# A two-layer gated cross-attention and expert kernel: six staging buffers in the opening and another way to build the routing lists

## What was changed

In the opening, three more buffers that are not yet in use serve as staging, so that six pieces can be on the way; all of the first batch's context is requested ahead of the constants. ScalarE and VectorE convert three context pieces ahead of the weight product and three pieces ahead of the queries; the low parts that GpSimd wrote move to VectorE. The back keys and back row of batch 0 come after the second tile's scores instead of the first's. In layer 1 the routed rows are turned ahead of the next batch's queries.

In the routing, TensorE adds up the marks of the earlier tiles itself, in one matmul per tile, and the place no longer waits for the sums on VectorE. A table is made by eight operations with a scalar per token, one per expert, which put the token number in the table; the multiplication by it goes. The matmuls of two tiles, or of all four for the last batch, gather in one bank, and one addition takes them to the lists.

```diff
slots = Ring(list(enumerate(own_stage)))
+
+        slots_0 = Ring(list(enumerate([*own_stage, xn.rearrange("p t d -> p (t d)")[:, 0:STAGE],
+                                       *(v.rearrange("p a c -> p (a c)") for v in (att[0].cv[:, :, :], att[0].vb[:, :, :]))])))
         slots_1 = Ring(list(enumerate([*own_stage, *att[1].stage])))
         slots_m = [Ring(list(enumerate([*own_stage, *exp[i].stage]))) for i in range(2)]
...
             if kind == "w":
-                return ("a", "d") if n[0] == 0 and n[1] in (0, 1) else ("d", "d") if n[0] else ("d", "p")
+                return ("a", "d") if n[0] == 0 and n[1] in (0, 1) else ("d", "d")
             if kind in ("cc", "cr"):
                 if n[1] == 0:
-                    return ("d", "d") if n[0] else ("a", "pd"[n[-1] % 2])
+                    return ("d", "d") if n[0] else ("a", "d")
                 return ("a", "p" if kind == "cr" and n[2] % 2 == 0 else "d") if n[0] else ("a", "d")
...
-            q.e.tensor_scalar(chosen_of(b), rank[:, :, :], float(TOP[layer]), None, ALU.is_lt).then_inc(*route_dve.mark())
+            q.e.tensor_scalar(chosen_of(b), rank[:, :, :], float(TOP[layer]), None, ALU.is_lt).then_inc(
+                *route_dve.mark(("chosen", layer, b)))
+
+        def vector_earlier(q, layer, b):
             if b == 0:
-                q.e.memset(earlier[:, 0, :], 0.0).then_inc(*route_dve.mark())
-            for i in range(b * TT, (b + 1) * TT):
+                q.e.memset(earlier[:, 0, :], 0.0).then_inc(*route_dve.mark(("earlier", layer, -1)))
+            for i in range(TT):
+                was, now = (earlier[:, b + (i > 0), :], earlier[:, b + 1, :])
                 q.wait_ge(*route_dve.last())
-                q.e.tensor_tensor(earlier[:, i + 1, :], earlier[:, i, :], chosen[:, i, :], ALU.add).then_inc(
-                    *route_dve.mark(("earlier", layer, b)))
+                q.e.tensor_tensor(now, was, chosen[:, b * TT + i, :], ALU.add).then_inc(*route_dve.mark(("earlier", layer, b)))
...
         def tensor_place(q, layer, b):
-            use, i = ("place", layer, b), b * TT
+            use = ("place", layer, b)
             bank, emptied = gen.take(use, route_dve, use)
             q.wait_ge(*emptied)
             if b == BATCH - 1:
-                stay_busy(q, bank, 11)
+                stay_busy(q, bank, 16)
             q.wait_ge(*half_in.of("half"))
-            q.wait_ge(*route_dve.of("earlier", layer, b))
+            q.wait_ge(*route_dve.of("chosen", layer, b))
+            q.wait_ge(*route_dve.of("earlier", layer, b - 1))
             q.e.matmul(bank[:, 0:TT * E], before, chosen_of(b).rearrange("p t e -> p (t e)"), start=True, stop=False,
                        skip_group_check=True)
-            mm = q.e.matmul(bank[:, 0:TT * E], ones, earlier[:, i:i + TT, :].rearrange("p t e -> p (t e)"), start=False,
-                            stop=True, skip_group_check=True)
+
+            for i in range(TT):
+                count = earlier[:, b, :] if i == 0 else chosen[:, b * TT + i - 1, :]
+                mm = q.e.matmul(bank[:, i * E:TT * E].rearrange("p (t e) -> p t e", e=E), ones,
+                                count.unsqueeze(1).to_broadcast([P, TT - i, E]), start=False, stop=i == TT - 1,
+                                skip_group_check=True)
             if b == EARLY[layer] - 1:
-                mm = q.e.matmul(bank[:, TT * E:TT * E + E], ones, earlier[:, i + TT, :], start=False, stop=True,
+                q.wait_ge(*route_dve.of("earlier", layer, b))
+                mm = q.e.matmul(bank[:, TT * E:TT * E + E], ones, earlier[:, b + 1, :], start=False, stop=True,
                                 skip_group_check=True)
             mm.then_inc(*route_pe.mark(use))
 
...
-            th, ph = tile_h[:, :, :].rearrange("p t e -> p (t e)"), part_h[:, :, :].rearrange("p t e -> p (t e)")
+            th, pf = tile_h[:, :, :].rearrange("p t e -> p (t e)"), part_f[:, :, :].rearrange("p t e -> p (t e)")
             q.e.tensor_copy(th, tile_i[:, :]).then_inc(*route_dve.mark())
-            q.e.tensor_copy(ph, part_i[:, :]).then_inc(*route_dve.mark(("part", layer, b)))
+            q.e.tensor_copy(pf, part_i[:, :]).then_inc(*route_dve.mark(("part", layer, b)))
             q.wait_ge(*half_in.of("half"))
             q.wait_ge(*route_dve.last())
             q.e.tensor_tensor(tokens_at[:, :, :, :].rearrange("p t e m -> p (t e) m"),
                               tiles_m.unsqueeze(1).to_broadcast([P, TT * E, M]), th.unsqueeze(2).to_broadcast([P, TT * E, M]),
-                              ALU.is_equal).then_inc(*route_dve.mark())
-            flat = tokens_at[:, :, :, :].rearrange("p t e m -> p t (e m)")
-            q.wait_ge(*route_dve.last())
-            q.e.tensor_tensor(flat, flat, col("token")[:, b * TT:(b + 1) * TT].unsqueeze(2).to_broadcast([P, TT, E * M]),
-                              ALU.mult).then_inc(*route_dve.mark(("at", layer, b)))
+                              ALU.is_equal).then_inc(*route_dve.mark(("at", layer, b)))
             if b == EARLY[layer] - 1:
                 vector_skip(q, layer, b)
 
...
         def vector_mark(q, layer, b, i):
             q.wait_ge(*(route_pe.of("put", layer, b, i - 2) if i >= 2 else route_dve.last()))
             q.wait_ge(*route_dve.of("part", layer, b))
-            q.e.tensor_tensor(onehot[i % 2], places.unsqueeze(1).to_broadcast([P, E, P]),
-                              part_h[:, i, :].unsqueeze(2).to_broadcast([P, E, P]), ALU.is_equal).then_inc(
-                *route_dve.mark(("mark", layer, b, i)))
+            token = col("token")[:, b * TT + i:b * TT + i + 1]
+            for n in range(E):
+                q.e.tensor_scalar(onehot[i % 2][:, n, :], places, part_f[:, i, n:n + 1], token, ALU.is_equal, ALU.mult).then_inc(
+                    *route_dve.mark(("mark", layer, b, i)))
+
+        def together(b):
+
+            return TT if b == BATCH - 1 else 2
 
         def tensor_put(q, layer, b, i):
-            use = ("put", layer, b, i)
-            bank, emptied = gen.take(use, route_dve, use)
-            q.wait_ge(*emptied)
-            if b == BATCH - 1:
-                stay_busy(q, bank, (22, 6, 6, 2)[i])
+            first = i - i % together(b)
+            use = ("lists", layer, b, first)
+            if i == first:
+                bank, emptied = gen.take(use, route_dve, use)
+                q.wait_ge(*emptied)
+                if b == BATCH - 1:
+                    stay_busy(q, bank, 18)
+            bank = gen.of(use)
             q.wait_ge(*route_dve.of("at", layer, b))
             q.wait_ge(*route_dve.of("mark", layer, b, i))
             for n in range(E):
                 mm = q.e.matmul(bank[:, n * M:(n + 1) * M], onehot[i % 2][:, n, :], tokens_at[:, i, n, :],
-                                start=n == 0, stop=n == E - 1, skip_group_check=True)
-            mm.then_inc(*route_pe.mark(use))
+                                start=n == 0 and i == first, stop=n == E - 1 and i == first + together(b) - 1,
+                                skip_group_check=True)
+            mm.then_inc(*route_pe.mark(("put", layer, b, i)))
 
         def vector_put(q, layer, b, i):
-            use = ("put", layer, b, i)
+
+            use = ("lists", layer, b, i)
             placed = gen.of(use)[:, 0:E * M]
...
-            q.wait_ge(*route_pe.of(*use))
+            q.wait_ge(*route_pe.of("put", layer, b, i + together(b) - 1))
...
-            for piece in [("w", 0, 0), *first[0:4], ("w", 0, 1)]:
-                fetch(q, piece, slots)
+            for piece in [("w", 0, 0), *first[0:4], ("w", 0, 1), *first[4:8], ("w", 0, 2)]:
+                fetch(q, piece, slots_0)
+            slots.go_on(slots_0)
+            sync_constants(q)
             for b in range(BATCH):
-                if b == 0:
-                    for piece in first[4:8]:
-                        fetch(q, piece, slots)
-                    sync_constants(q)
-                    fetch(q, ("w", 0, 2), slots)
...
                     if i == 0:
                         if b:
                             tensor_turn_out(q, b - 1)
+                            tensor_back_keys(q, b)
+                            tensor_back_row(q, b)
                         else:
                             tensor_fold_back(q)
+                    elif i == 1 and b == 0:
                         tensor_back_keys(q, b)
                         tensor_back_row(q, b)
...
             convert(q, "a", [("w", 0, 0)])
             scalar_apply(q, "in", 0, 0)
-            convert(q, "a", [first[0]])
+            convert(q, "a", first[0:3])
             scalar_fold(q, 0)
             scalar_turn_x(q, "xl", 0, 0)
+            convert(q, "a", [first[3], ("w", 0, 1), first[4]])
             scalar_queries(q, 0, 0)
-            convert(q, "a", first[1:3])
-            convert(q, "a", [first[3], ("w", 0, 1)])
+            convert(q, "a", first[5:8])
             for b in range(BATCH):
...
         def vector_attention_0(q):
```

(80 more changed lines are left out.)

## The computation

```python
# x (4, 512, 256), ctx (4, 1601, 256); 8 experts, top 4 in layer 0, top 2 in layer 1
x = x + tanh(g_xattn[0]) * two_way_attention(layernorm(x), ctx)   # both directions, mixed by a sigmoid gate
x = x + tanh(g_ffn[0]) * experts_0(layernorm(x))
x = x + tanh(g_xattn[1]) * attention_1(layernorm(x), ctx)
x = x + tanh(g_ffn[1]) * experts_1(layernorm(x))

def experts(x):                     # both layers in outline
    logits = x @ router             # layer 1: + gate_b
    chosen = top_k(logits, K)
    weights = softmax over the chosen
    return sum over chosen e of weights[e] * (gelu(x @ up[e]) @ down[e])
```

## Where the time went without the edit

| what | before |
|---|---|
| time, median of 3 runs | 1485.34 us (1482.5 to 1488.21) |
| profiled execution: time, span | 1495.64 us, 1493.8 us |
| PE busy | 1387.1 us (93%) |
| PE weight loads busy | 1270.5 us (85%) |
| DVE busy | 786.8 us (53%) |
| ACT busy | 736.9 us (49%) |
| POOL busy | 491.1 us (33%) |
| 30 to 40 us: PE busy, granted clock, GB/s | 9.46 us, 0.67, 205 |
| 40 to 50 us: PE busy, granted clock, GB/s | 3.12 us, 0.67, 25 |
| 50 to 60 us: PE busy, granted clock, GB/s | 9.61 us, 0.82, 1 |

### Its profile

The page is one execution under the profiler, slowest core; times in us unless marked ns, Lnnn a source line. Parts: engine busy times, 40 slices in busy tenths (PEclk is TensorE's granted clock), DMA queues, the critical chain, the costliest instruction groups (busy, mean ns, idle before and its releaser), DMA issues. The chain is left out here.

```text
span 1493.8 us, 25944 instructions
## 1 busy us (share of the span) xinstructions
PE 1387.1 (93%) x10086; PEld 1270.5 (85%) x10086; DVE 786.8 (53%) x1664; ACT 736.9 (49%) x1399; POOL 491.1 (33%) x383
## 2 busy tenths in 40 slices
PE   6799989989998899999999999899999879999997
PEld 5685876966965899999999999898989859999996
DVE  3545665666566553552554323456767865455421
ACT  3345544444444454555555445454544336566553
POOL 1200100100102565655665444202101126666643
PEclk9899999999999999999999999999999899999999
DMA  4302121022022543553553223312312145555322
GB/s 136 118 12 68 43 73 61 29 75 72 1 73 67 162 119 83 145 127 68 140 151 56 47 52 59 94 44 76 104 48 86 40 156 156 126 159 129 66 53 38
DMA packets 73680, 127.57 MB, mean 85 GB/s; under 512 B 7952, under 2 KB 53664, under 8 KB 73504
## 3 DMA queue, kind: packets, MB, share of 16 engines
q1 hardware_dynamic: 46816, 81.92, 16.5%
q0 software_dynamic: 26688, 43.34, 15.1%
HBM read 100.44 MB, written 24.79 MB: 84 GB/s over the span
## 5 line engine op out<-in xcount | busy, mean ns | idle before, releaser
L2436 DVE TENSOR_TENSOR m_hidden_lo<-m_act_out,m_hidden_hi 128x512 fp32r<-128x512 f32 x224 | 155.2, 693 | 365.2 <-ACT m_hidden_hi L2378 310.7
L420 PE MATMUL banks<-m_down_hi,m_hidden_hi 128*128 128x256 f32 x896 | 258.6, 289 | 5.8 <-DVE m_hidden_lo L2436 4.2
L420 PE MATMUL banks<-m_down_lo,m_hidden_hi 128*128 128x256 f32 x896 | 255.3, 285 | 2.6 <-issue 2.4
L420 PE MATMUL banks<-m_down_hi,m_hidden_lo 128*128 128x256 f32 x896 | 255.2, 285 | 0.0
L420 PE MATMUL banks<-m_xt_hi,m_up_hi 128*128 128x256 f32 x640 | 185.4, 290 | 0.9 <-DVE m_xt_lo L2419 0.7
L420 PE MATMUL banks<-m_xt_lo,m_up_hi 128*128 128x256 f32 x640 | 181.7, 284 | 0.0
L420 PE MATMUL banks<-m_xt_hi,m_up_lo 128*128 128x256 f32 x640 | 181.7, 284 | 0.0
L420 PEld LDWEIGHTS banks<-m_down_hi,m_hidden_hi 128*128 128x128 f32 x896 | 171.4, 191 | 10.6 <-DVE m_hidden_lo L2436 5.4
L420 PEld LDWEIGHTS banks<-m_down_lo,m_hidden_hi 128*128 128x128 f32 x896 | 171.5, 191 | 2.6 <-issue 2.6
L420 PEld LDWEIGHTS banks<-m_down_hi,m_hidden_lo 128*128 128x128 f32 x896 | 171.5, 191 | 1.0 <-issue 0.8
L2378 ACT ACTIVATE m_hidden_hi<-m_act_out 128x512 fp32r<-128x512 f32 x224 | 141.5, 632 | 7.1
(11 more groups left out here) (366 smaller groups left out, 3528.4 us busy)
## 6 DMA issues: line engine op xcount, KB each, us to landing
stage<-in_down SPq DMA_DIRECT2D x22, 512.0 KB
stage<-in_ctx_cols SPq DMA_DIRECT2D x26, 402.0 KB
stage<-in_ctx_rows SPq DMA_DIRECT2D x20, 512.0 KB
stage<-in_up SPq DMA_DIRECT2D x20, 512.0 KB
m_stage<-in_up SPq DMA_DIRECT2D x11, 512.0 KB
m_stage<-in_down SPq DMA_DIRECT2D x10, 512.0 KB
rows<-xn SPq DMA_DIRECT2D x8, 528.0 KB, 3.3
stage<-in_ctx_picked SPq DMA_DIRECT2D x8, 512.0 KB
```

What stands on the lines that cost most here:

```text
L420: mm = q.e.matmul(dst, a, b, start=first and n == 0, stop=last and n == 2, skip_group_check=True)
L2436: q.e.tensor_tensor(lo, m.act[(n * HP + h) % ACTS], f32(hi), ALU.subtract).then_inc(*hidden_lo.mark((layer, n, h)))
```

## Timing with the edit

New time over old: 0.9881, so faster.

The changed kernel took 1467.05 us (median of 4 runs, 1463.4 to 1474.01) against 1485.71 us before: 18.7 us less. The ratio is 0.9881, with a 95% interval of 0.9838 to 0.9924. The profiled execution took 1465.47 us, and its span is 1463.7 us. The execution profiled before lay about 10 us above its median, so the two spans differ by more than the change is worth; what follows compares stretches, not spans.

The account below looks back on a forecast made before the run. TensorE, busy 93% of the span, was taken to bound the kernel through its waits and lower clock. Opening 12 us plus routing 7 us gave 19 us: 1485.3 - 19 = 1466 us, range 1457 to 1478.

Parts of the forecast that it names:

- The opening is bound by waits of TensorE for late operands: Opening: TensorE waits of 6.9, 3.2 and 2.6 us for late-converted operands mostly go; net gain 12 us.
- the prediction took back 3: Opening, 30 to 60 us: without idle time before it, TensorE work at 0.67 to 0.82 of the clock gains 3 us.
- three staging buffers hold everything: Opening: context rows start only at 30 us because of three stages; with six, waits totalling 12.7 us mostly go.
- The back keys no longer cover the first softmax: Opening: back keys now come after the second scores, adding 3 to 4 us of new waiting.
- The routing of the last batch shortens: Last batch's routing: the path of 11.9 us becomes about 8 us, saving 3.5 us per layer, 7 us in two.
- the sums of 0.75 us were to leave this path: Last batch's routing: the sums, 0.75 us, go off the path to the finished lists.
- Eight small operations make a table: Routing tables: eight scalar operations take about 1.0 us together, as independent small ones overlap, against one operation of 1.23 us.
- The strongest way to slower: Routing tables at 3.0 us add 57 us to VectorE; half reaching TensorE gives near 1497 us; slower given 0.03.

## Afterwards

### Why the prediction came out right, and for partly wrong reasons

The main cause of the 18.7 us is the order in which ScalarE and VectorE convert the first batch's context. That order alone, put into the kernel before, took 13.2 us off (1470.98 against 1484.15 us, ratio 0.991, 0.9892 to 0.9928). The total of 19 us was forecast and 18.7 measured, but that it fits is luck: the forecast adds a term that was too small, with the wrong cause, and one that was zero when measured alone.

1. *The opening is bound by waits of TensorE for late operands, worth 12 us.* The place was right, the size too small: VectorE's maximum over the third tile's scores starts 17.1 us earlier (75.88 to 58.74 us). TensorE's listed waits ahead of it fell from 25.1 to 13.9 us, 11.2 us of it. Much of the rest is the clock, granted at 0.67, 0.67 and 0.82 between 30 and 60 us before and at 0.91, 0.92 and 1.00 after. The score matmuls show the two levels: in the old kernel they start 0.335 us apart for 402 columns (the level of 1.2 GHz) after a wait of 2.6 us, and in the changed kernel's first tile, with no wait just ahead of it, 0.185 us apart (the level of 2.4 GHz). TensorE's timeline before:

```profile
31.01 0.54 PE L420 MATMUL banks<-a_ctx_cols_lo,a_cols_hi 128*128 128x402 f32 x1
31.34 0.54 PE L420 MATMUL banks<-a_ctx_cols_hi,a_cols_lo 128*128 128x402 f32 x1
```

and after:

```profile
27.37 0.34 PE L420 MATMUL banks<-a_ctx_cols_lo,a_cols_hi 128*128 128x402 f32 x1
27.55 0.35 PE L420 MATMUL banks<-a_ctx_cols_hi,a_cols_lo 128*128 128x402 f32 x1
27.74 0.35 PE L420 MATMUL banks<-a_ctx_cols_hi,a_cols_hi 128*128 128x402 f32 x1
```

An estimate from such start-to-start times: behind its waits the old kernel ran about 22 score matmuls at 0.335 us and 12 of 512 columns at 0.43 us instead of 0.23, the changed kernel about 9 score matmuls at 0.335 us; the difference is some 4 us, where the prediction took back 3. What is left of the 17.1 us was not split further. The Trainium skill, page "TensorE: Matmul & The Clock Gate", section "What's actually happening", says that the array's clock follows how busy it has been; the trace agrees, since the old kernel's low stretches follow the waits of 2.6 and 6.9 us, and the changed kernel's second tile, behind waits of 1.2 and 0.5 us, starts at 0.335 us too.

2. *The operands are late because three staging buffers hold everything.* This step was wrong. Six buffers in the kernel before changed nothing (1485.74 us, ratio 1.0003, 0.9986 to 1.0021), and three buffers in the changed kernel cost nothing (1466.7 us against 1467.05). The context's rows were requested at 30 us, which looked like the cause. But in the kernel before with six buffers all of them were requested by 31.4 us and no transfer ran between 35 and 50 us, yet their conversion on ScalarE began at 42.4 us. ScalarE had sat idle for 9.8 us ahead of the first tile's softmax, and the conversion came right behind that softmax, since the program had put it there; the conversion of the weight product, which the back keys need, stood behind it, and TensorE waited the same 6.9 us. The wait was in the list of ScalarE, which it worked through in order, and not in the transfer. That the buffers were held so long came from the same order: with the new order alone, three buffers came free early enough for the rows to be requested from 16.4 us on. The trace before already showed it: VectorE's wait ahead of its part of the rows was for ScalarE, not for a transfer, and ScalarE had the softmax, then the rows, then the weight product.

```profile
40.26 1.27 ACT L925 ACTIVATE a_probs<-banks,nbias 128x1206 f32<-128x1206 f32 x1 [6.88 <-DVE nbias L911]
...
42.08 2.00 ACT L519 ACTIVATE a_ctx_rows_hi<-stage 128x1024 fp32r<-128x1024 f32 x2
43.98 0.59 ACT L548 ACTIVATE a_weights_hi<-banks 128x512 fp32r<-128x512 f32 x1
```

```profile
44.11 2.52 DVE L527 TENSOR_TENSOR a_ctx_rows_lo<-stage,a_ctx_rows_hi 128x1024 fp32r<-128x1024 f32 x1 [3.88 <-ACT a_ctx_rows_hi L519]
...
47.17 0.68 DVE L555 TENSOR_TENSOR a_weights_lo<-banks,a_weights_hi 128x512 fp32r<-128x512 f32 x1
```

3. *The back keys no longer cover the first softmax, 3 to 4 us.* The new waits are 1.2 us for the softmax and 0.5 us right behind it. With the back keys put first again in the changed kernel, the third tile's maximum stayed where it was (58.10 against 58.74 us), since a wait of 2.4 us for the weight product took their place; so in the opening this term is nearly nothing. The total of those runs (1474.19 us, 1466.89 to 1475.67) doesn't settle it further.

4. *The routing of the last batch shortens by 3.5 us a layer, 7 us in two.* This term was zero when measured alone: the new routing on the old opening took 1485.52 us against 1485.42 (ratio 1.0007, 0.9988 to 1.0026). From the chosen marks to the finished list there were 12.74 us before and 12.50 after in layer 0, and 12.75 and 12.81 in layer 1. One step of it was wrong from the start: the sums of 0.75 us were to leave this path, but VectorE still makes them on it, between the first table and the second.

5. *Eight small operations make a table in about 1.0 us, against 1.23 for one.* Here the routing's gain went. The eight took 1.88 us: each lasts about 0.31 us and they start some 0.22 us apart. Four tables thus cost 2.6 us more and the sums between them 0.8, about what the earlier place (0.8 us), the dropped multiplication (0.8) and the dropped additions and waits between the tables (2.0) gave. With one operation per table and the multiplication put back, and the rest of the new routing kept, the path fell to 11.24 and 10.62 us, and the time to 1459.4 us. The prediction named no rows for its 1.0 us. Independent operations of 32 elements do start 0.1 us apart in the old trace (480.55 and 480.65 us); those of 128 elements don't. The Trainium skill, page "VectorE: DVE Perf Modes", section "The TRN2 errata — SBUF-src ops pay a fixed extra latency per instruction", says that many small tiles pay that latency once each, and one large tile only once; the trace agrees in its direction, with 1.88 us for eight of 128 elements and 1.23 us for one of 1024, but the two also differ in their operands, so no run here shows that latency by itself.

6. *The strongest way to slower: a table of 3.0 us, and half of 57 us on VectorE reaching TensorE, 1497 us.* Half of 57 us on top of 1466 is 1494.5 us, not 1497. A table came to 1.88 us, so 32 tables added 0.65 us each, 21 us. On the old opening this and the routing's savings together left the time where it was; with one operation per table and the multiplication back, the changed kernel was 7.6 us faster, of which the paths of the last batches show 3.4 us.

The parts: 13.2 us (10.7 to 16.0) from the order of the conversions and nothing from routing or buffers alone, against 18.7 us (11.3 to 24.1). In the single profiled executions the changed kernel is ahead of the one with the new order alone by 1.6 us at the third tile's maximum and by 3.9 us at the finished list of layer 0 (470.87 against 474.80 us). What the remaining 5.5 us are, whether the place of the back keys, the low parts moved from GpSimd to VectorE, the routing together with the new opening (no run had the whole new opening with the old routing) or scatter, was not settled.

### What to carry to other kernels

When an operand is late, follow the wait back through each engine's own list before adding buffers: ask what the converting engine did just before, and whether that work itself waits for something later in the chain. Work that is needed early belongs ahead of a softmax or any other long dependency in such a list. Before one wide operation is split into narrow ones with scalars, take the start-to-start time of an operation of that very size from a trace; and check a right total by its parts, since two errors can cancel.

### What the runs showed of the hardware that was not expected

VectorE ran independent operations of 128 elements in 16-bit with two scalars per partition at 0.22 us from start to start and about 0.31 us each, slower per table than one operation of 1024 elements with two tensor operands (1.23 us). Six staging buffers instead of three, put alone into the kernel before, had the last rows requested at 31.1 us instead of 45.6 and gave no time at all (1485.74 us, ratio 1.0003).
